# Attention 1 of a two-layer block: groups 1 to 7 project as three products of rounded halves, with one weight buffer

## The chip, the core and the metric

The program runs on one core of one Trainium2 chip. Its engines are PE (TensorE: matmuls, and PEld, the weight loads that run beside them), DVE (VectorE), ACT (ScalarE), POOL (GpSimd) and SP (SyncE, which issues the DMAs here). The metric is the time of one execution in microseconds (us), the median of several runs.

## What is computed

Two layers over 1024 tokens of width 256, all in fp32. In each layer the normalised tokens go through an attention and through a feed-forward network, whose result gates the attention. The change lies in the attention of the second layer ("attention 1"):

```python
xn = _layernorm(x, axis=-1)                  # 1024 tokens x 256
q = (x @ Wq.T + bq)...                       # 32 heads of 64; here x is xn
k = (x @ Wk.T + bk)...                       # 8 key heads of 64: 4 query heads share one
v = (x @ Wv.T + bv)...
q, k = apply_rope(q), apply_rope(k)
scores = einsum('bkgsd,bktd->bkgst', qg, k) * SCALE * key_weights
a = softmax(where(causal, scores, -inf))
o = einsum('bkgst,bktd->bkgsd', a, v)
return o @ Wo.T + bo
```

The reference passes batch 1 and S = 1024.

## The kernel before

Attention 1 is done in G1 = 8 groups, each with one key head and its HPG = 4 query heads. All engines walk through the same hand-written order: `step(i, p)` for group i, in it four heads hh = 0 to 3, in each head twelve slots c = 0 to 11, one for each causal piece of the scores. Steps 1 to 6 are a hardware loop of two steps per turn; p is the parity of the group. The order within a slot is that of the code, and each engine works strictly in its own order; semaphores tie the engines together.

In slot c of a head PE does `scores` (L1213 and L1215, three banks in turn), `maxima` for the head two ahead (L1229, two banks in turn), the pieces of `values` that the table VALUES gives (L1248, fp32), and in slots 8 to 11 the transposes of the next heads (L1284). ACT does `exps` (L1689), in slots 1 and 7 `copy_sums` (L1699), and the upper halves of the transposed queries (`upper_q`, L1713). DVE reduces the maxima (L1467, L1471), copies outputs in slots 1 and 7 (`copy_outputs`, L1517), scales a finished head in slot 10 (`scale`, L1528), and takes the lower halves (`lower_q` L1509, `lower_k` L1503). POOL masks the diagonal pieces (`keep`, L1820). The first `values` of a new half waits for both `copy_outputs` and `copy_sums` of the half before (semaphores `o_copied`, `sum_copied`).

Head 1 of each step (hh = PJ_HH = 1) also carries the projection of the next group: in slots 0 to 7 PE's `project` for token tile t = c (L1261), 2 fp32 matmuls over the two halves k of the 256 inputs, 384 columns each (4 heads, key, value). They go to a single PSUM bank, so `project(t + 1)` waits until DVE's `bias(t)` has emptied it (`biased`): L1482 writes the values V1, L1483 the rest RAW1. POOL's `swap` (L1808) and DVE's `rope` (L1493, L1497; two slots behind `bias`) rotate them into ROT1. In slots 8 and 10 PE turns the keys (L1272), and DVE's `lower_k` (L1503) is what the last `turn_q` of the head (L1284) waits for.

The group's weights WR1 and biases BR1 have two buffers (p). SP loads group i + 1 at the start of step i (`load_group`, L1028 to L1032); POOL scales them by the head's key weight at the start of head 0 of step i (`scale_weights`, L1794, L1798), ahead of that head's `keep`. Group 0 is projected earlier, in `begin`. The output weights `wo1` are loaded in two halves: into WO1A after step 0 (L1190), and over XNT, the transposed tokens, before step 7 (L1195).

Attention 0, which is not touched, already projects as three products of rounded halves: L732 on PE, with the halves of its weights made by ACT (L895) and DVE (L817). Tiles of type FR hold fp32 rounded for PE's fp32r product.

Of the kernel before, what the change touches and what calls it, by code (L numbers as in the profile page):

```python
# [5 lines left out]
F32 = mybir.dt.float32  # L6
# [8 lines left out]
P = 128  # L15
# [72 lines left out]
def build(nc, din, dout):  # L88
    with ExitStack() as ctx:
# [936 lines left out]
        def load_group(sp, g, p):  # L1026

            sp.dma_start(WR1[:, p], din["w1"][:, bass.ds(g * QKV, QKV)]  # L1028
                         .rearrange("(k p) n -> p k n", p=P)).then_inc(w1_loaded[p], 16)
            sp.dma_start(BR1[:, p, :], din["b1"][bass.ds(g, 1), :].to_broadcast([P, QKV])  # L1030
                         ).then_inc(w1_loaded[p], 16)
            sp.dma_start(KW[:, p, :], din["kw"][bass.ds(g, 1), :].to_broadcast([P, HPG])  # L1032
                         ).then_inc(w1_loaded[p], 16)

        QL = sb1("QL", [HD1 + 1, HPG, S], FR)
        KHL = sb1("KHL", [P, 2, S], FR)
        KH = sb1("KH", [HD1 + 1, 2, S], FR)
# [10 lines left out]
        MT = sb1("MT", [T, 2, P], FR)  # L1048
# [25 lines left out]
        wo1_loaded, w1_scaled, w1_link = (sem("wo1_loaded"), sem("w1_scaled"), sem("w1_scale_link"))  # L1074
        ones_set, o_scaled = sem("ones_set"), sem("o1_scaled")
# [15 lines left out]
        WO1 = [WO1A[:, c, :] for c in range(NPAIR // 2)] + [WO1B[:, c, :] for c in range(NPAIR // 2)]  # L1091
# [36 lines left out]
        PJ_HH = 1  # L1128
        ROPE_LAG = 2
# [4 lines left out]

        def head_at(i, p, hh, ahead):

            return HPG * i + hh + ahead, (hh + ahead) % HPG, (p + (hh + ahead) // HPG) % 2, i + (hh + ahead) // HPG

# [11 lines left out]
        with nc.Block() as block:  # L1150
            @block.sync
            def _(sp):
                def step(i, p):
# [35 lines left out]
                wo1 = din["wo1"].rearrange("(h p) n -> p h n", p=P)  # L1189
                sp.dma_start(WO1A[:], wo1[:, 0:NPAIR // 2, :]).then_inc(wo1_loaded, 16)  # L1190
# [3 lines left out]
                sp.wait_ge(biased, T * G1)  # L1194
                sp.dma_start(WO1B, wo1[:, NPAIR // 2:NPAIR, :]).then_inc(wo1_loaded, 16)  # L1195
# [8 lines left out]
            def _(pe):  # L1204
# [48 lines left out]
                def project(g, p, t):  # L1253
                    bank, banks = projection_bank(g, t)
                    if t == 0:
                        pe.wait_ge(w1_scaled, g + 1)
# [48 lines left out]
                def logits(t):  # L1305
                    pe.wait_ge(xn_copied, t // 2 + 1)
                    for k in range(KT):
                        nc.tensor.matmul(LOGITS1[:, t, :], XNT[:, k, t * P:(t + 1) * P],
# [3 lines left out]
                def ax(j):  # L1312
# [3 lines left out]
                    for k in range(KT):  # L1316
                        ins = nc.tensor.matmul(PS[:, B_M + j, :], F1[:, KT * D + k * P:KT * D + (k + 1) * P],
                                               XNT[:, k, j * 512:(j + 1) * 512], start=(k == 0), stop=(k == KT - 1))
# [19 lines left out]
                def ffn_base(t):  # L1338
                    pe.wait_ge(xn_copied, NT)
                    ge(pe, f_silu, t // 2 * 2 - 2)  # L1340
                    for k in range(KT):
                        nc.tensor.matmul(ffn_bank(t), XNT[:, k, t * P:(t + 1) * P], F1[:, k * D:(k + 1) * D],
# [589 lines left out]
```

## Time and profile before

| | us |
|---|---|
| median of 3 runs | 1431.97 (1431.12 to 1432.22) |
| the profiled execution | 1431.36 |
| its span on the core, first to last instruction | 1429.6 |
| granted TensorE clock, mean over the span | 0.988 of full speed |

| engine | busy us | share of the span |
|---|---|---|
| PE | 1353.5 | 95% |
| PEld | 1048.8 | 73% |
| DVE | 997.0 | 70% |
| ACT | 674.6 | 47% |
| POOL | 519.7 | 36% |

Attention 1's heads run from about 764 us to 1370 us. Busy shares are means over stages with different limits, so the argument goes by single heads. A matmul's end in the trace is modelled and matmuls overlap: cost is read from start to start. A bracket in a row is the engine's idle time before the instruction and what ended it.

### The profile page before, as it was taken

The numbers are of one execution on the slowest core, as the hardware profiler recorded it, in microseconds if no ns is written. First come the engines' busy times: TensorE is split into PE (matmuls) and PEld (weight loads), VectorE is DVE, ScalarE is ACT, GpSimd is POOL, SyncE is SP. The second block draws the span as 40 slices with busy tenths as digits, with TensorE's granted clock in tenths as the row PEclk, the third lists the DMA queues.
The fourth block names the chain that finished last, engine by engine and source line by source line (L and its number), as shares of the span: only waits on it lengthen the run. The fifth ranks groups of instructions, "written<-read, shape, count | busy, mean of one in ns | idle before, by whom it ended". The sixth has DMA issues, their size and how long they took to land. (4 is left out here: it accounts for less than half of the span.)

```text
span 1429.6 us, 25264 instructions
## 1 busy us (share of the span) xinstructions
PE 1353.5 (95%) x6899; PEld 1048.8 (73%) x6899; DVE 997.0 (70%) x2451; ACT 674.6 (47%) x1810; POOL 519.7 (36%) x1097
## 2 busy tenths in 40 slices
PE   4899999799999999999979999999999999999999
PEld 4678888699999999988756565656556555656577
DVE  5575555699999999982565867676776768676421
ACT  2334333366666666670025453545464555546410
POOL 2142221577777777741111223232213222231130
PEclk9999999899999999999989999999999999999999
DMA  6643430110100010001000020101000010101000
GB/s 197 151 132 101 115 100 0 34 35 17 33 21 29 27 22 28 6 2 47 4 1 18 16 62 9 33 16 33 16 26 18 12 32 15 32 8 53 17 23 22
DMA packets 48758, 55.83 MB, mean 39 GB/s; under 512 B 17720, under 2 KB 43408, under 8 KB 48688
## 3 DMA queue, kind: packets, MB, share of 16 engines
q1 hardware_dynamic: 48688, 55.04, 13.8%
q8 instruction: 26, 0.43, 0.1%
q14 instruction: 44, 0.36, 0.1%
HBM read 53.45 MB, written 1.31 MB: 38 GB/s over the span
## 5 line engine op out<-in xcount | busy, mean ns | idle before, releaser
L1689 ACT ACTIVATE PT<-PS 128x512 f32<-128x512 f32 (+3 forms) x384 | 185.3, 490 | 251.5 <-PE PS L1215 248.4
L1248 PE MATMUL PS<-PT,V 128*65 128x512 f32 (+3 forms) x768 | 290.0, 486 | 7.2 <-DVE BIG L1517 3.7
L1820 POOL TENSOR_SCALAR_AFFINE_SELECT PT<-PT 128x128 f32<-128x128 f32 x256 | 88.4, 352 | 350.8 <-ACT PT L1689 350.1
L1213 PE MATMUL PS<-QH,KHL 128*128 128x512 f32 (+3 forms) x384 | 199.0, 518 | 0.0
L1467 DVE CUSTOM_DVE_ANT_0 PS<-PS,MASKW 128x128 f32<-128x128 f32 (+3 forms) x256 | 126.0, 496 | 93.9 <-PE PS L1229 70.8
L1248 PEld LDWEIGHTS PS<-PT,V 128*65 128x65 f32 x768 | 98.4, 137 | 94.2 <-issue 45.7
L1229 PE MATMUL PS<-KHL,QH 128*128 128x512 f32 (+3 forms) x384 | 137.9, 360 | 8.5 <-DVE MN L1467 5.5
L1215 PE MATMUL PS<-QL,KH 65*128 65x512 f32 (+3 forms) x384 | 133.3, 348 | 0.0
L1808 POOL TENSOR_TENSOR TMP<-RAW,T 128x160 f32<-128x160 f32 x128 | 67.5, 549 | 162.6 <-DVE RAW L1483 98.5
L1471 DVE TENSOR_REDUCE MN<-PS 128x1 f32<-128x512 f32 x128 | 87.5, 683 | 30.7 <-PE PS L1229 30.7
L732 PE MATMUL PS<-WRH,XH 128*128 128x384 f32 x256 | 98.0, 383 | 3.7 <-DVE WRL L817 2.8
L1261 PE MATMUL PS<-WR,XNT 128*128 128x384 f32 x256 | 97.5, 507 | 4.1 <-DVE RAW L1483 4.0
L1213 PEld LDWEIGHTS PS<-QH,KHL 128*128 128x128 f32 x384 | 72.9, 190 | 37.2 <-issue 18.1
L625 DVE TENSOR_TENSOR BIG<-BIG 128x512 f32<-128x512 f32 x48 | 43.0, 895 | 80.3 <-ACT BIG L589 71.3
L1215 PEld LDWEIGHTS PS<-QL,KH 65*128 65x128 f32 x384 | 73.0, 190 | 30.2 <-issue 14.4
L927 ACT ACTIVATE PT<-PS 128x256 f32<-128x256 f32 (+1 forms) x128 | 47.2, 369 | 101.1 <-PE PS L762 100.5
L1713 ACT ACTIVATE QH<-PS 64x512 fp32r<-64x512 f32 x128 | 75.2, 587 | 34.0 <-PE PS L1284 32.2
L1229 PEld LDWEIGHTS PS<-KHL,QH 128*128 128x128 f32 x384 | 73.5, 192 | 23.1 <-DVE MN L1467 9.1
L732 PE MATMUL PS<-WRH,XL 128*128 128x384 f32 x256 | 87.5, 342 | 0.0
L589 ACT ACTIVATE BIG<-PS 128x512 f32<-128x512 f32 x48 | 28.7, 598 | 124.2 <-PE PS L554 124.2
L732 PE MATMUL PS<-WRL,XH 128*128 128x384 f32 x256 | 87.3, 341 | 0.0
L812 DVE TENSOR_TENSOR RAW<-PS,BR 128x384 f32<-128x384 f32 x128 | 70.2, 549 | 9.8 <-PE PS L732 8.9
(243 smaller groups left out, 3409.2 us busy)
## 6 DMA issues: line engine op xcount, KB each, us to landing
WR<-in_w SPq DMA_DIRECT2D x24, 384.0 KB, 3.3
ROWS<-reciprocals SPq DMA_DIRECT2D x32, 256.0 KB, 3.5
BIG<-routing_weights SPq DMA_DIRECT2D x16, 384.0 KB, 5.4
BR<-in_b SPq DMA_DIRECT2D x24, 192.0 KB, 3.4
BIG<-routing_weights SPq DMA_DIRECT2D x16, 256.0 KB, 4.9
BIG<-in_gate_t SPq DMA_DIRECT2D x8, 384.0 KB, 5.8
BIG<-in_up_t SPq DMA_DIRECT2D x8, 384.0 KB, 6.4
BIG<-in_down_t SPq DMA_DIRECT2D x8, 384.0 KB, 6.8
```

The lines of the kernel that those rows point to most:

```text
L732: ins = nc.tensor.matmul(PS[:, B_PJ + t % 2, 0:QKV], a[:, k, t * P:(t + 1) * P], w[:, p, k, :], start=(k == 0 and x == 0), stop=(k == KT - ...
L812: v.tensor_tensor(RAW[:, p, t, :], PS[:, B_PJ + t % 2, 0:QKV], BR[:, p, :], ALU.add).then_inc(biased, 1)
L1213: nc.tensor.matmul(bank, KHL[:, p, j * P:(j + 1) * P], QH[:, hh, first:first + w], start=True, stop=False)
L1215: ins = nc.tensor.matmul(bank, KH[:, p, j * P:(j + 1) * P], QL[:, hh, first:first + w], start=False, stop=True)
L1229: nc.tensor.matmul(bank, QH[:, hh, t * P:(t + 1) * P], KHL[:, p, first:first + w], start=True, stop=True).then_inc(m_scored, 1)
L1248: ins = nc.tensor.matmul(PS[0:HD1 + 1, B_O, first - half * 512:512], V1[:, p, j, :], PT[:, at:at + w], start=(j == 0), stop=end)
L1261: ins = nc.tensor.matmul(PS[:, bank, 0:QKV], XNT[:, k, t * P:(t + 1) * P], WR1[:, p, k, :], start=(k == 0), stop=(k == KT - 1))
L1467: v.tensor_tensor_reduce(out=bank, in0=bank, in1=MASKW[:, 512 - w:512], scale=-1.0, scalar=-FAR, op0=ALU.add, op1=ALU.min, accum_out=dst). ...
L1471: v.tensor_reduce(dst, bank, AX, ALU.max, negate=True).then_inc(m_reduced, 1)
L1689: nc.scalar.activation(PT[:, at:at + w], PS[:, B_ST + c % 3, 0:w], ACT.Exp).then_inc(expd, 1)
L1713: nc.scalar.activation(QH[rows, slot, b * 512:b * 512 + 512], PS[0:HD1, B_PJ if b else B_T, :], ACT.Copy).then_inc(q_upper, 1)
L1820: g_.affine_select(out=x, in_=x, pattern=[[1, P]], compare_op=ALU.is_ge, fill=zero, base=0, channel_multiplier=-1).then_inc(kept, 1)
```

## The change

For groups 1 to 7 `project` takes three fp32r products per k, x_up w_up + x_up w_low + x_low w_up, in place of one fp32 product. For that:

- X1H and X1L, halves of the tokens, are made once in step 0, head 0: ACT's `upper_x` in slots 1 and 3, DVE's `lower_x` in slots 3 and 5. XNT itself moves into a part of BIG that is free then.
- W1H and W1L, halves of a group's weights, are made in head 0 of each step 0 to 6: ACT's `upper_w` in slot 6, DVE's `lower_w` in slot 9.
- WR1 and BR1 have one buffer; `load_group` waits for `biased` of the group before.
- `wo1` is loaded in three parts: 10 of 16 rows into ROT1 in head 2 of step 7, 4 into T1 and 2 into WR1 before step 7. The load after step 0 is gone. MT moves into rows 96 to 103 of the tile that holds KH.

Group 0 still projects in fp32. The diff, cut to its core:

```diff
-        XNT = sb1("XNT", [P, KT, S])
-        WR1 = sb1("WR1", [P, 2, KT, QKV])
-        BR1 = sb1("BR1", [P, 2, QKV])
+        X1H = sb1("X1H", [P, KT, S], FR)
+        X1L = sb1("X1L", [P, KT, S], FR)
+        XNT = BIG[:].rearrange("p (k j s) -> p k j s", j=2, s=S)[:, 6:8, :, 0:512]
+        WR1 = sb1("WR1", [P, KT, QKV])
+        W1H = sb1("W1H", [P, KT, QKV], FR)
+        W1L = sb1("W1L", [P, KT, QKV], FR)
+        BR1 = sb1("BR1", [P, QKV])
...
-        WO1A = sb1("WO1A", [P, NPAIR // 2, D])
-        WO1B = XNT[:].rearrange("p k s -> p (k s)").rearrange("p (h n) -> p h n", n=D)
+        WO1A = ROT1[:].rearrange("p t n -> p (t n)")[:, 0:10 * D].rearrange("p (h n) -> p h n", n=D)
+        WO1B = T1[:].rearrange("p t n -> p (t n)")[:, 0:4 * D].rearrange("p (h n) -> p h n", n=D)
+        WO1C = WR1[:].rearrange("p k n -> p (k n)")[:, 0:2 * D].rearrange("p (h n) -> p h n", n=D)
...
+        SLOT_X = (1, 3)
+        SLOT_W = (6, 9)
...
+        def load_group(sp, g, p):
+            ge(sp, biased, T * g)
+            sp.dma_start(WR1[:], din["w1"][:, bass.ds(g * QKV, QKV)]
...
+                        if hh == 2 and isinstance(i, int) and i == G1 - 1:
+                            sp.wait_ge(q_turned, 2 * NHEAD)
+                            sp.dma_start(WO1A, wo1[:, 0:10, :]).then_inc(wo1_loaded, 16)
...
-                sp.dma_start(WO1A[:], wo1[:, 0:NPAIR // 2, :]).then_inc(wo1_loaded, 16)
...
-                sp.wait_ge(biased, T * G1)
-                sp.dma_start(WO1B, wo1[:, NPAIR // 2:NPAIR, :]).then_inc(wo1_loaded, 16)
+                sp.wait_ge(roped, T * G1)
+                sp.wait_ge(w1_split, G1 - 1)
+                sp.dma_start(WO1B, wo1[:, 10:14, :]).then_inc(wo1_loaded, 16)
+                sp.dma_start(WO1C, wo1[:, 14:16, :]).then_inc(wo1_loaded, 16)
...
                 def project(g, p, t):
...
+                            pe.wait_ge(x1_split, KT)
+                            pe.wait_ge(w1_split, g)
...
+                    terms = [(xn_tile, WR1)] if first else [(x1_upper_tile, W1H), (x1_upper_tile, W1L),
+                                                              (x1_lower_tile, W1H)]
                     for k in range(KT):
-                        ins = nc.tensor.matmul(PS[:, bank, 0:QKV], XNT[:, k, t * P:(t + 1) * P],
-                                               WR1[:, p, k, :], start=(k == 0), stop=(k == KT - 1))
+                        for n, (a, w) in enumerate(terms):
+                            ins = nc.tensor.matmul(PS[:, bank, 0:QKV], a(k, t), w[:, k, :],
...
+                def lower_x(k):
+                    dve.wait_ge(x1_upper, k + 1)
...
+                    v.tensor_tensor(low, XNT[:, k], up,
+                                    ALU.subtract).then_inc(x1_split, 1)
+
+                def lower_w(g):
+                    dve.wait_ge(w1_upper, g)
+                    v.tensor_tensor(W1L[:], WR1[:], W1H[:].bitcast(F32), ALU.subtract).then_inc(w1_split, 1)
...
+                            if hh == PJ_HH - 1 and isinstance(i, int) and i == 0 and c - 2 in SLOT_X:
+                                lower_x(SLOT_X.index(c - 2))
+                            if hh == PJ_HH - 1 and c == SLOT_W[1] and real(i + 1, G1):
+                                lower_w(i + 1)
...
+                def upper_w(g):
+                    act.wait_ge(w1_scaled, g + 1)
+                    nc.scalar.activation(W1H[:], WR1[:], ACT.Copy).then_inc(w1_upper, 1)
...
+                            if hh == PJ_HH - 1 and isinstance(i, int) and i == 0 and c in SLOT_X:
+                                upper_x(SLOT_X.index(c))
+                            if hh == PJ_HH - 1 and c == SLOT_W[0] and real(i + 1, G1):
+                                upper_w(i + 1)
```

## Rows read from the trace of the kernel before

**Rows 1.** Busy time by stretch (us, instructions), granted clock, DMA: head 0, head 1.

```profile
842.66:858.66 16.00, 15.68 (x71) 9.99 (x70) 10.59 (x27) 9.34 (x19) 4.93 (x12) 1.00 0.06 18
858.66:888.43 29.77, 28.27 (x111) 16.66 (x110) 23.61 (x62) 10.54 (x21) 10.56 (x24) 1.00 0.03 10
```

**Rows 2.** Timeline, DVE, head 1: start us, us, what [idle before <-releaser].

```profile
861.73 0.23 DVE L1482 TENSOR_TENSOR V<-PS,BR 128x64 f32<-128x64 f32 x1 [1.58 <-PE PS L1261]
...
864.00 0.23 DVE L1482 TENSOR_TENSOR V<-PS,BR 128x64 f32<-128x64 f32 x1 [0.66 <-PE PS L1261]
...
866.27 0.23 DVE L1482 TENSOR_TENSOR V<-PS,BR 128x64 f32<-128x64 f32 x1 [1.12 <-PE PS L1261]
...
868.88 0.22 DVE L1482 TENSOR_TENSOR V<-PS,BR 128x64 f32<-128x64 f32 x1 [0.39 <-PE PS L1261]
...
871.33 0.22 DVE L1482 TENSOR_TENSOR V<-PS,BR 128x64 f32<-128x64 f32 x1 [0.59 <-PE PS L1261]
...
873.75 0.23 DVE L1482 TENSOR_TENSOR V<-PS,BR 128x64 f32<-128x64 f32 x1 [0.27 <-PE PS L1261]
...
876.03 0.23 DVE L1482 TENSOR_TENSOR V<-PS,BR 128x64 f32<-128x64 f32 x1 [0.33 <-PE PS L1261]
...
878.92 0.23 DVE L1482 TENSOR_TENSOR V<-PS,BR 128x64 f32<-128x64 f32 x1
```

**Rows 3.** Timeline, PE, end of head 1: the transposes that wait for `lower_k`.

```profile
888.02 0.66 PE L1284 MATMUL PS<-ID,ROT 128*128 128x128 f32 x4 [0.87 <-DVE KHL L1503]
```

**Rows 4.** Timeline, PE, head 1: the first projection tile, four records in fp32.

```profile
860.23 1.46 PE L1261 MATMUL PS<-WR,XNT 128*128 128x384 f32 x4
```

**Rows 5.** Timeline, PE, attention 0: second and last of a tile's six products.

```profile
302.46 0.34 PE L732 MATMUL PS<-WRL,XH 128*128 128x384 f32 x1
...
303.16 0.33 PE L732 MATMUL PS<-WRH,XL 128*128 128x384 f32 x1
```

**Rows 6.** Lines L895 and L817 of attention 0: count, duration ns min/median/max, first and last start.

```profile
L895 ACT ACTIVATE WRH<-WR x16: 836/857/859, 251.5 to 580.6; 128x768 fp32r<-128x768 f32 x16
...
L817 DVE TENSOR_TENSOR WRL<-WR,WRH x16: 948/950/960, 252.3 to 590.6; 128x768 fp32r<-128x768 f32 x16
```

**Rows 7.** Timeline, ACT, head 0, slot 7: `exps` and `copy_sums`.

```profile
850.96 0.60 ACT L1689 ACTIVATE PT<-PS 128x512 f32<-128x512 f32 x1 [0.20 <-PE PS L1215]
851.59 0.59 ACT L1699 ACTIVATE ROWS<-PS 1x512 f32<-1x512 f32 x1
```

**Rows 8.** Timeline, PE, head 0, slot 9: `values` of the new half.

```profile
852.65 1.88 PE L1248 MATMUL PS<-PT,V 128*65 128x512 f32 x4
```

**Rows 9.** Timeline, DVE, head 0, slots 9 and 10.

```profile
853.92 0.68 DVE L1509 TENSOR_TENSOR QL<-PS,QH 64x512 fp32r<-64x512 f32 x1 [0.36 <-ACT QH L1713]
855.59 0.70 DVE L1467 CUSTOM_DVE_ANT_0 PS<-PS,MASKW 128x512 f32<-128x512 f32 x1 [0.99 <-PE PS L1229]
```

**Rows 10.** Timeline, POOL, head 1: two of the swaps.

```profile
875.44 1.01 POOL L1808 TENSOR_TENSOR TMP<-RAW,T 128x160 f32<-128x160 f32 x2 [1.41 <-DVE ROT L1497]
...
880.62 1.26 POOL L1808 TENSOR_TENSOR TMP<-RAW,T 128x160 f32<-128x160 f32 x2 [1.89 <-DVE ROT L1497]
```

**Rows 11.** Timeline, DVE, head 1: `rope` of two tiles.

```profile
876.57 0.48 DVE L1493 TENSOR_TENSOR ROT<-RAW,T 128x320 f32<-128x320 f32 x1
877.08 0.49 DVE L1497 TENSOR_TENSOR ROT<-ROT,TMP 128x320 f32<-128x320 f32 x1
...
880.87 0.62 DVE L1493 TENSOR_TENSOR ROT<-RAW,T 128x320 f32<-128x320 f32 x1
881.52 0.70 DVE L1497 TENSOR_TENSOR ROT<-ROT,TMP 128x320 f32<-128x320 f32 x1
```

**Rows 12.** Timeline, DVE, step 0, head 0, slots 5 to 7.

```profile
771.36 0.69 DVE L1471 TENSOR_REDUCE MN<-PS 128x1 f32<-128x512 f32 x1 [0.89 <-PE PS L1229]
772.49 0.43 DVE L1467 CUSTOM_DVE_ANT_0 PS<-PS,MASKW 128x256 f32<-128x256 f32 x1 [0.44 <-PE PS L1229]
```

**Rows 13.** Timeline, POOL, head 0: start of the weights' scaling.

```profile
842.67 0.21 POOL L1794 TENSOR_TENSOR KW<-KW,KC 128x4 f32<-128x4 f32 x1 [0.61 <-DMA KW<-in_kw]
```

More of the change, by code:

```diff
@@ L1024, in build @@
         t1_loaded = sem("t1_loaded")
[L1026 to L1033, printed above, removed]
         QL = sb1("QL", [HD1 + 1, HPG, S], FR)
         KHL = sb1("KHL", [P, 2, S], FR)
-        KH = sb1("KH", [HD1 + 1, 2, S], FR)
+        KEYS1 = sb1("KEYS1", [P, 2, S], FR)
+        KH = KEYS1[0:HD1 + 1]
+        MT = KEYS1[96:96 + T, 0, 0:2 * P].rearrange("t (s n) -> t s n", s=2)
         PT = sb1("PT", [P, 36 * P])
@@ L1090, in build @@
             sem("out1_stored"))
-        WO1 = [WO1A[:, c, :] for c in range(NPAIR // 2)] + [WO1B[:, c, :] for c in range(NPAIR // 2)]
+        WO1 = [w[:, c, :] for w, n in ((WO1A, 10), (WO1B, 4), (WO1C, 2)) for c in range(n)]
         n_link, xn_ready, xn_turned, xn_copied = (sem("ln1_link"), sem("ln1_ready"), sem("ln1_turned"),
@@ L1133, in build, with xn_tile, x1_upper_tile, x1_lower_tile @@
         SWAPS = 3
+        def load_group(sp, g, p):
+            ge(sp, biased, T * g)
+            sp.dma_start(WR1[:], din["w1"][:, bass.ds(g * QKV, QKV)]
+                         .rearrange("(k p) n -> p k n", p=P)).then_inc(w1_loaded[p], 16)
+            sp.dma_start(BR1[:], din["b1"][bass.ds(g, 1), :].to_broadcast([P, QKV])
+                         ).then_inc(w1_loaded[p], 16)
+            sp.dma_start(KW[:, p, :], din["kw"][bass.ds(g, 1), :].to_broadcast([P, HPG])
+                         ).then_inc(w1_loaded[p], 16)
         def head_at(i, p, hh, ahead):
             return HPG * i + hh + ahead, (hh + ahead) % HPG, (p + (hh + ahead) // HPG) % 2, i + (hh + ahead) // HPG
+        def xn_tile(k, t):
+            return XNT[:, k, t // NT, t % NT * P:(t % NT + 1) * P]
+        def x1_upper_tile(k, t):
+            return X1H[:, k, t * P:(t + 1) * P]
+        def x1_lower_tile(k, t):
+            return X1L[:, k, t * P:(t + 1) * P]
         def projection_bank(g, t):
@@ L1152, in _ @@
             def _(sp):
+                wo1 = din["wo1"].rearrange("(h p) n -> p h n", p=P)
                 def step(i, p):
@@ L1254, in project @@
                     bank, banks = projection_bank(g, t)
+                    first = isinstance(g, int) and g == 0
                     if t == 0:
-                        pe.wait_ge(w1_scaled, g + 1)
+                        if first:
+                            pe.wait_ge(w1_scaled, 1)
+                        else:
+                            pe.wait_ge(x1_split, KT)
+                            pe.wait_ge(w1_split, g)
                         ge(pe, q_split, 2 * (HPG * (g - 1) + PJ_HH + HEADS_Q))
                     ge(pe, biased, T * g + t + 1 - banks)
+                    terms = [(xn_tile, WR1)] if first else [(x1_upper_tile, W1H), (x1_upper_tile, W1L),
+                                                              (x1_lower_tile, W1H)]
                     for k in range(KT):
-                        ins = nc.tensor.matmul(PS[:, bank, 0:QKV], XNT[:, k, t * P:(t + 1) * P],
-                                               WR1[:, p, k, :], start=(k == 0), stop=(k == KT - 1))
+                        for n, (a, w) in enumerate(terms):
+                            ins = nc.tensor.matmul(PS[:, bank, 0:QKV], a(k, t), w[:, k, :],
+                                                   start=(k == 0 and n == 0),
+                                                   stop=(k == KT - 1 and n == len(terms) - 1))
                     ins.then_inc(projected, 1)
@@ L1317, in ax @@
                         ins = nc.tensor.matmul(PS[:, B_M + j, :], F1[:, KT * D + k * P:KT * D + (k + 1) * P],
-                                               XNT[:, k, j * 512:(j + 1) * 512], start=(k == 0), stop=(k == KT - 1))
+                                               XNT[:, k, j], start=(k == 0), stop=(k == KT - 1))
                     ins.then_inc(f_ax, 1)
@@ L1498, in rope @@
                         .then_inc(roped, 1)
+                def lower_x(k):
+                    dve.wait_ge(x1_upper, k + 1)
+                    x = (X1L[:, k, :], X1H[:, k, :].bitcast(F32))
+                    low, up = (y.rearrange("p (j n) -> p j n", j=2) for y in x)
+                    v.tensor_tensor(low, XNT[:, k], up,
[3 more added lines that the diff above has]
+                    v.tensor_tensor(W1L[:], WR1[:], W1H[:].bitcast(F32), ALU.subtract).then_inc(w1_split, 1)
                 def lower_k(g, p, b):
@@ L1700, in copy_sums, with upper_x @@
                                          ACT.Copy).then_inc(sum_copied, 1)
+                def upper_x(k):
+                    act.wait_ge(f_sum, T)
+                    nc.scalar.activation(X1H[:, k, :].rearrange("p (j n) -> p j n", j=2), XNT[:, k], ACT.Copy).then_inc(x1_upper, 1)
+                def upper_w(g):
+                    act.wait_ge(w1_scaled, g + 1)
+                    nc.scalar.activation(W1H[:], WR1[:], ACT.Copy).then_inc(w1_upper, 1)
                 def upper_k(g, p, b):
@@ L1795, in scale_weights @@
                     pool.wait_ge(w1_link, g + 1)
-                    for cols in [WR1[:, p, k, 0:NQ] for k in range(KT)] + [BR1[:, p, 0:NQ]]:
+                    for cols in [WR1[:, k, 0:NQ] for k in range(KT)] + [BR1[:, 0:NQ]]:
                         x = cols.rearrange("p (h d) -> p h d", d=HD1)
```

15 lines of the change are left out of this document (7 added, 8 removed).

## The prediction

> **What bounds the kernel now.** I read three views, in this order. First the busy time by stretch, which cuts a step of attention 1 into its heads [rows 1]: head 0 takes 16.00 us with PE busy 15.68, and head 1, which also projects the next group, takes 29.77 with PE busy 28.27 and DVE 23.61. The granted clock is 1.00 in both, the upper level of 2.4 GHz. So PE sets the pace of the heads without a projection. In head 1 two engines are near their limit, and a busy share can't say which one decides; the second view does. It is DVE's timeline at the eight `bias` operations of head 1 [rows 2]. Before each of the first seven DVE is idle, for 1.58, 0.66, 1.12, 0.39, 0.59, 0.27 and 0.33 us, and each time the projection (L1261) ends the wait: up to there PE is the slower of the two. Before the eighth there is no idle time. From the seventh `bias` on DVE is the slower one, until the transposes at 888.02, which stood 0.87 us idle for DVE's `lower_k` [rows 3]. The reader should see this turn-over inside one head; it decides how much of a faster projection counts. The third view is PE's timeline of a projection, before and in attention 0, for the price of a tile.
>
> **The projection itself.** Because there is one PSUM bank, tiles run as a ring: product on PE, `bias` on DVE, next product. In fp32 a tile's four records take 1.46 us from the first start to the last end [rows 4]. Attention 0 runs the very product that the change adds, same 384 columns, same three terms, same two k: the second to the last of its six records start 0.70 us apart in four steps, 0.175 each, and the last takes 0.33 [rows 5]. Six in a row thus take 5 x 0.175 + 0.33 = 1.21 us from the first start to the last end, weight loads included, as these ran with theirs. (The first record of that tile starts early behind short transposes, a matter of the modelled start, so I leave it out.) The saving is 1.46 - 1.21 = 0.25 us per tile. (The granted clock is 0.988 of full speed as a mean over the whole span, so both stages ran at the upper level.)
>
> For tiles 0 to 6 each such 0.25 brings the next `bias` forward by as much, provided that DVE had at least 0.25 us of idle time there. It had: the smallest is 0.27 [rows 2]. PE's other work in the slot moves along with it. Tile 7 gains nothing, as `bias(7)` waits for DVE's own queue; what follows up to `lower_k` is DVE's work and keeps its length. PE has the 0.87 us [rows 3] and its own 0.25 there in hand. The sum is 7 groups x 7 tiles x 0.25 = 12.2 us. Bounds: eight tiles would give 14.0; five, if DVE takes over at the tight 0.27 already, 8.75.
>
> **Halves of the weights, seven times, in head 0.** Attention 0 shows both operations in their size: ACT 0.86 us, DVE 0.95 us [rows 6]. `upper_w` comes behind `exps` of slot 6, in ACT's queue ahead of `exps` of slot 7, `copy_sums` and the exps of slots 8 and 9. ACT had 0.20 us idle before 850.96; `copy_sums` ended at 851.59 + 0.59 = 852.18 [rows 7], and the `values` that need it began at 852.65 [rows 8]. Moved by 0.86 - 0.20 = 0.66, it ends at 852.84, and with the small delay of a semaphore `values` starts some 0.2 us late. If ACT overlaps the start of one instruction with the end of the other, nothing is late. Bounds 0 to 0.27 per group; I take 0.15, together 1.0 us. Scores hardly mind, as they have three banks. `lower_w` in slot 9 stands in DVE's queue ahead of `lower_q`; DVE was idle 0.36 and 0.99 us around that one [rows 9], 1.35 together, and 0.95 fits. I cost it at nothing; without this cover it would be 0.95 a group.
>
> **Halves of the tokens, once, in step 0.** Sizes scaled from [rows 6] by 1024/768: 1.14 us on ACT and 1.27 on DVE, twice each. DVE has idle times of 0.89 and 0.44 us there [rows 12]; `lower_x(1)` follows the reduction that ends at 772.05, so the one at 772.49 starts about 0.8 late, and `maxima`, with two banks, feels part of it. I take 0.4 us; the bounds are 0 and 2.5 (both DVE operations in full).
>
> **A shared way to SBUF.** `rope` reads two SBUF tiles while POOL swaps. Where they overlap, both get longer: the L1493 at 880.87 took 0.62 instead of 0.48 and the L1497 behind it 0.70 instead of 0.49 [rows 11], beside a swap of 1.26 us instead of 1.01 [rows 10]. The swap that began at 875.44 ended at 876.45, 0.12 us ahead of the L1493 at 876.57. When the tiles close up by 0.25, this and its like begin to overlap. From nothing to one pair as at 880.87 in each group (0.14 + 0.21): 0 to 0.35; I take 0.1, nearer to no overlap, because the overlap is 0.13 at most: 0.7 us together. The Trainium skill ("SBUF — State Buffer", section "Who interferes with whom") states that a VectorE instruction with two SBUF inputs and a GpSimd one that reads SBUF exclude each other for the whole instruction; the lengthened rows agree in kind, and by that rule the time would be the 1425.4 us of the second rival below.
>
> **Buffers and loads.** `load_group` now waits for the group before to be through `bias`. That happens at the end of head 1, and SP comes to the load after head 3's work, so the wait has long been met and nothing queues behind it. POOL begins to scale the weights at 842.67 [rows 13], while the slot of `upper_w` comes at 850.96 - 0.20 = 850.76 [rows 7]. The load of output weights after step 0 no longer stands ahead of group 2's weights (POOL waited 0.61 us there [rows 13], off the path). The new load in head 2 of step 7 waits for turns that ended two heads before, is issued behind that head's reciprocals with about half a head left until the next transfer, and the final product comes two heads later: nothing. The other two replace one of a larger size. I take 0 for all of it, with that 0.61 us as the bound either way.
>
> **The sum.** -12.2 + 1.0 + 0.4 + 0.7 = -10.1 us. From the profiled execution, 1431.36, that makes 1421.3; the median of the runs shown is 0.6 higher, so 1421.3 to 1421.9, and I say 1421.6. About 0.2% (2.9 us) is what a measurement of this kernel can tell from no change.
>
> **Rivals.**
> 1. DVE's queue closes up behind the faster ring, tile 7 counts as well, and nothing is lost elsewhere: 1431.4 - 14.0 = 1417.4. For it: DVE's queue moves forward too. Against it: no idle time before `bias(7)` [rows 2]. Chance 0.08.
> 2. DVE takes over early. The earlier L1493s run into POOL's swaps and wait them out, and the tiles with 0.27 and 0.33 us of room lose theirs: five tiles count, and 7 x 0.2 = 1.4 us (of the 0.35 above) go to the swaps: -8.75 + 1.0 + 0.4 + 1.4 = -5.95, 1425.4. For it: the lengthened rows [rows 10, 11]. Against it: the overlaps are short. Chance 0.20.
> 3. The change doesn't do what it says: head 1 follows DVE's queue in all of its tiles, and only the costs remain, 1431.4 + 2.1 = 1433.5. Against it: seven waits, each ended by L1261 [rows 2]. Chance 0.05.
> 4. Slower: the halves have no cover in head 0, where PE is busy 15.68 of 16.00 us [rows 1]. Standing in the in-order queues of ACT and DVE ahead of what PE waits for, they come in full: 7 x (0.86 + 0.95) + 2 x (1.14 + 1.27) = 17.5 us against 12.2, which gives 1436.7. It decides from the point at which a group pays more than 12.2/7 = 1.74 us for its halves. Against it: 1.35 us of idle DVE at the very place [rows 9], and `copy_sums` with 0.47 us in hand [rows 7, 8]. Chance 0.05.
>
> **How the numbers follow.** The forecast, seven tiles and costs within their bounds, has 0.62 and reaches from 1419 (no costs) to 1425. To leave out no more than 2 in 10 the range takes in the first rival and the second: 1417 to 1427. Rivals 1 and 2 and the forecast are faster by over 0.2% (0.90), rival 3 is within it (0.05), rival 4 slower (0.05).
>
> **What would show it.** Right: in the profile after, L1261 has six records per tile some 0.175 us apart; head 1 lasts 28.0 to 28.1 us instead of 29.77; DVE's idle time before the first seven `bias` is shorter by 0.25 each and still there; tile 7 has none; the wait for `lower_k` stays near 0.9. Head 0 lasts 16.0 to 16.3 us, with a small wait of `values` for ROWS (L1699's line). Wrong: idle times before `bias` that vanish from tile 4 or 5 on (rival 2), lengthened L1493 in most tiles, a wait for the lower halves (X1L, W1L) at the first product of a group, head 0 at 17 us or more (rival 4). A product pitch other than 0.175, or more weight-load idle time between the six, would break the first step.

## The result and the profile after

The changed kernel takes 1425.0 us, the median of seven runs (1419.1 to 1426.7), beside 1431.1 us for the kernel before in seven runs of the same chip: a ratio of 0.9954, 95% interval 0.9937 to 0.9971. That is 6.1 us less, where 10.1 were forecast. The time lies within the range, 3.4 us above the forecast; two of the places where it went were not in the sum at all.

| | before | after |
|---|---|---|
| profiled execution, us | 1431.36 | 1426.46 |
| its span | 1429.6 | 1424.7 |
| PE busy | 1353.5 | 1343.0 |
| DVE busy | 997.0 | 1005.2 |
| ACT busy | 674.6 | 684.6 |

In these executions the first scores of attention 1 begin anywhere from 759.2 to 766.8 us after the start, whatever the kernel, as the stage ahead varies. So below I compare lengths from the first `scores` of one head to those of the next, taken from PE's timeline; they agree to some 0.05 us from step to step.

First, step 1's four heads by busy time in stretches; columns are those of [rows 1], which has heads 0 and 1 of before.

```profile
841.08:857.18 16.10, 15.78 (x72) 9.91 (x70) 11.50 (x28) 10.08 (x20) 4.39 (x11) 1.00 0.06 18
857.18:885.27 28.09, 26.34 (x127) 18.94 (x126) 23.63 (x62) 10.66 (x21) 10.62 (x24) 1.00 0.04 11
885.27:901.33 16.06, 15.49 (x72) 9.92 (x71) 11.26 (x28) 10.64 (x21) 3.00 (x8) 1.00 0.07 19
901.33:917.24 15.91, 15.72 (x72) 9.90 (x70) 10.99 (x29) 9.46 (x19) 3.33 (x10) 1.00 0.19 57
```

Head 1 is 28.09 us instead of 29.77, with PE 1.93 us less busy and DVE as busy as it was. Head 0 is 0.10 longer. Head 2, which took 15.85, is 0.21 longer.

Second, DVE's timeline at the eight `bias` operations (L1512 now), which answers [rows 2].

```profile
860.01 0.22 DVE L1512 TENSOR_TENSOR V<-PS,BR 128x64 f32<-128x64 f32 x1 [1.35 <-PE PS L1290]
...
862.03 0.23 DVE L1512 TENSOR_TENSOR V<-PS,BR 128x64 f32<-128x64 f32 x1 [0.42 <-PE PS L1290]
...
864.06 0.23 DVE L1512 TENSOR_TENSOR V<-PS,BR 128x64 f32<-128x64 f32 x1 [0.87 <-PE PS L1290]
...
866.43 0.23 DVE L1512 TENSOR_TENSOR V<-PS,BR 128x64 f32<-128x64 f32 x1 [0.16 <-PE PS L1290]
...
868.65 0.22 DVE L1512 TENSOR_TENSOR V<-PS,BR 128x64 f32<-128x64 f32 x1 [0.35 <-PE PS L1290]
...
870.83 0.23 DVE L1512 TENSOR_TENSOR V<-PS,BR 128x64 f32<-128x64 f32 x1
...
872.85 0.22 DVE L1512 TENSOR_TENSOR V<-PS,BR 128x64 f32<-128x64 f32 x1
...
875.77 0.23 DVE L1512 TENSOR_TENSOR V<-PS,BR 128x64 f32<-128x64 f32 x1
```

Each idle time is shorter by 0.23 to 0.27; the one of 0.27 is used up, the one of 0.33 falls to 0.08, too little for a bracket, and the eighth tile had none to give. The sum of the eight fell from 5.0 to 3.3 us, which is the 1.7 by which the head got shorter.

Third, PE's timeline: a projection tile [rows 4, 5], and the wait for `lower_k` [rows 3].

```profile
858.67 0.42 PE L1290 MATMUL PS<-W1H,X1H 128*128 128x384 f32 x1
858.93 0.33 PE L1290 MATMUL PS<-W1L,X1H 128*128 128x384 f32 x1
859.09 0.34 PE L1290 MATMUL PS<-W1H,X1L 128*128 128x384 f32 x1
859.27 0.35 PE L1290 MATMUL PS<-W1H,X1H 128*128 128x384 f32 x1
859.46 0.34 PE L1290 MATMUL PS<-W1L,X1H 128*128 128x384 f32 x1
859.63 0.34 PE L1290 MATMUL PS<-W1H,X1L 128*128 128x384 f32 x1
...
884.86 0.66 PE L1314 MATMUL PS<-ID,ROT 128*128 128x128 f32 x4 [0.88 <-DVE KHL L1544]
```

From the second record to the sixth it is 0.70 us in four steps, 0.175 each, as attention 0 had them. The wait for `lower_k` stays at 0.88.

Now the places that cost. Head 2 first: ACT's timeline in the kernel before and in the changed one, from the same slot on, and PE's wait there.

```profile
889.94 0.60 ACT L1689 ACTIVATE PT<-PS 128x512 f32<-128x512 f32 x1
890.43 0.25 ACT L1694 ACTIVATE MT<-PS 8x128 fp32r<-8x128 f32 x1
890.59 0.46 ACT L1689 ACTIVATE PT<-PS 128x384 f32<-128x384 f32 x1
891.08 0.59 ACT L1699 ACTIVATE ROWS<-PS 1x512 f32<-1x512 f32 x1
```

```profile
886.78 0.60 ACT L1734 ACTIVATE PT<-PS 128x512 f32<-128x512 f32 x1
887.40 0.26 ACT L1739 ACTIVATE KEYS<-PS 8x128 fp32r<-8x128 f32 x1
887.69 0.49 ACT L1734 ACTIVATE PT<-PS 128x384 f32<-128x384 f32 x1
888.21 0.59 ACT L1744 ACTIVATE ROWS<-PS 1x512 f32<-1x512 f32 x1
...
888.94 1.04 PE L1270 MATMUL PS<-PT,V 128*65 128x512 f32 x2 [0.46 <-ACT ROWS L1744]
```

The copy of the turned maxima into MT (`copy_maxima`) used to begin 0.49 us behind the `exps` ahead of it, before that one's end, and the next `exps` 0.16 behind the copy. Now it begins at 0.62, past the end, and the next one 0.29 behind. `copy_sums` comes 0.3 late, and the late `values` wait for it 0.46 us; in the kernel before they waited 0.26, for DVE's `copy_outputs`.

The larger loss is at the turns of the hardware loop, of which there are two. Busy time by stretch of the last head of a turn and the first of the next: both turns of the kernel after, with the 3.4 us behind the first pause of PE.

```profile
977.46:994.11 16.65, 16.23 (x72) 9.90 (x70) 11.34 (x29) 9.46 (x19) 3.87 (x11) 1.00 0.20 54
994.11:1013.30 19.19, 17.05 (x70) 11.02 (x70) 11.35 (x27) 10.09 (x20) 3.92 (x10) 0.91 0.06 17
997.30:1000.70 3.40, 3.40 (x13) 2.85 (x12) 1.12 (x4) 1.43 (x4) 0.29 (x1) 0.51 0.00 0
1133.58:1150.43 16.85, 16.22 (x71) 9.92 (x70) 11.33 (x29) 9.46 (x19) 4.08 (x11) 1.00 0.20 53
1150.43:1169.24 18.81, 17.11 (x69) 10.57 (x70) 11.22 (x27) 10.08 (x20) 3.71 (x10) 0.91 0.06 17
```

The same of the kernel before, first turn:

```profile
981.87:997.80 15.93, 15.74 (x72) 9.93 (x70) 10.86 (x29) 9.34 (x19) 3.17 (x10) 1.00 0.19 55
997.80:1014.96 17.16, 15.72 (x71) 9.98 (x70) 10.83 (x27) 9.45 (x19) 4.66 (x11) 1.00 0.07 17
```

A turn took 33.1 us (33.2 at the second) and now takes 35.8 and 35.7. The timelines at the turn, PE and DVE of the kernel after, then of the one before:

```profile
994.11 0.49 PE L1235 MATMUL PS<-QH,KHL 128*128 128x512 f32 x1 [0.23 <-issue]
...
996.67 0.30 DVE L1497 CUSTOM_DVE_ANT_0 PS<-PS,MASKW 128x128 f32<-128x128 f32 x1 [2.77 <-issue]
...
997.15 1.40 PE L1270 MATMUL PS<-PT,V 128*65 128x256 f32 x4 [2.14 <-issue]
```

```profile
1001.05 0.30 DVE L1467 CUSTOM_DVE_ANT_0 PS<-PS,MASKW 128x128 f32<-128x128 f32 x1 [2.76 <-issue]
...
1001.46 0.44 PE L1229 MATMUL PS<-KHL,QH 128*128 128x384 f32 x1 [1.22 <-DVE MN L1467]
```

Before, DVE stood for 2.76 us at its own turn, with no releaser in the trace, and PE waited 1.22 us for its maxima. After, PE itself stands for 2.14 us, not for any other engine, and behind it the granted clock is 0.51, the lower level of 1.2 GHz, for 3.4 us. (At the second turn the row of this pause, 1.70 us, names POOL's `keep`. In the kernel before, the same `values` start at 998.72, ahead of that `keep` at 999.48, so they don't need it.) PE's instruction queue tells why PE stood; the pages' DMA part, before and after:

```profile
q8 instruction: 26, 0.43, 0.1%
```

```profile
q8 instruction: 45, 0.74, 0.2%
```

These are fetches of 16 KB of PE's instructions. In the kernel before, the loop's first pass (steps 1 and 2) has six of them, and none happens between 978 and 1310 us: the loop's body stays with the engine. In the kernel after it is fetched again on every pass, eight or nine fetches each, four of them between 989.6 and 1001.4 us. One of them starts at 994.38, just behind the first `scores` of the new pass, and takes 1.4 us; PE's pause begins at 995.01.

The account, in us, by sums of head lengths: seven heads 1 -11.5, five heads 0 away from the turns +0.6, seven heads 2 +1.4, the two turns +5.2, the rest -0.1: -4.4 of the -4.9 by which the span fell, with -0.5 ahead of the first scores. (The 6.1 of the medians has an interval from 4.2 to 9.0.) Of the 5.2 us at the turns, 0.2 is what head 0 pays elsewhere too, so 5.0 is the turns' own.

### The profile page after: what moved, and what is told of

Its sections match the earlier page's. It is cut to its first block and busy times, and to the rows that moved or that the text cites. A ratio compares the mean times of both kernels' runs of the same rounds, so it can differ in the third digit from the quotient of the medians.

```text
span 1424.7 us, 25527 instructions
## 1 busy us (share of the span) xinstructions
PE 1343.0 (94%) x7011; PEld 1065.2 (75%) x7011; DVE 1005.2 (71%) x2460; ACT 684.6 (48%) x1819; POOL 521.3 (37%) x1097
## 5 line engine op out<-in xcount | busy, mean ns | idle before, releaser
L1235 PE MATMUL PS<-QH,KHL 128*128 128x512 f32 (+3 forms) x384 | 183.0, 477 | 0.7 <-issue 0.7
L1237 PE MATMUL PS<-QL,KEYS 65*128 65x512 f32 (+3 forms) x384 | 133.9, 349 | 0.0
L1501 DVE TENSOR_REDUCE MN<-PS 128x1 f32<-128x512 f32 x128 | 87.5, 684 | 28.2 <-PE PS L1251 28.2
L1237 PEld LDWEIGHTS PS<-QL,KEYS 65*128 65x128 f32 x384 | 73.6, 192 | 22.8 <-issue 14.6
L773 PE MATMUL PS<-PT,RAW 128*128 128x128 f32 x480 | 74.7, 275 | 2.1 <-ACT PT L928 2.1
```

The source lines that it names most:

```text
L773: nc.tensor.matmul(out, RAW[:, p, t - 1 + a, 2 * HD0:3 * HD0], PT0[:, t % 2, a * P:(a + 1) * P], start=(a == (0 if t else 1)), stop=False)
L1235: nc.tensor.matmul(bank, KHL[:, p, j * P:(j + 1) * P], QH[:, hh, first:first + w], start=True, stop=False)
L1237: ins = nc.tensor.matmul(bank, KH[:, p, j * P:(j + 1) * P], QL[:, hh, first:first + w], start=False, stop=True)
L1501: v.tensor_reduce(dst, bank, AX, ALU.max, negate=True).then_inc(m_reduced, 1)
```

## The experiments

My theory after the result: the projection saves what was forecast, and the two turns and head 2 take back 6.6 us. Rivals for the turns: a stall of the added waits or of the single buffer, or of DVE.

**PE's loop written out, in the changed kernel and in the one before.**

```diff
-                with pe.Fori(1, G1 - 2, 2) as i:
+                for i in range(1, G1 - 2, 2):
                     step(i, 1)
                     step(i + 1, 0)
```

> The changed kernel with PE's hardware loop over steps 1 to 6 written out; the other engines keep their loops. In the changed kernel the two turns of the loop cost PE 3.8 and 3.7 us against 1.2 and 1.3 before (heads 3 and 0 on either side of a turn, against the same heads elsewhere). Theory A, PE fetches its instructions anew at each turn because the longer body no longer stays in its store: without turns the jump back is gone, so 5.0 us go if the other engines' turns still cost 1.2 each, and 7.5 if not: 1417.5 to 1420, and no half clock at the turns. Theory B, the single buffers make PE wait for weights or for a load where the loop turns: the same waits stand in the written-out order, 1425, unchanged.

> The kernel before with PE's hardware loop written out, nothing else. Theory A: the body of before stays in PE's store (PE's instruction queue moves nothing from 1001 us to 1309 us), so a turn costs little: 0 to 2.5 us less, 1428.6 to 1431.1. Against the written-out changed kernel this is the change without its loop: by the steps of the prediction 10.1 us, by theory B 6. Theory B: 1431, unchanged.

Measured: 1422.1 us for the one, ratio 0.994 (0.9921 to 0.996), and 1429.8 for the other, ratio 1.0004 (0.9993 to 1.0016). In the changed kernel the turns went to 33.2 and 33.5 us, with the clock at its upper level; in the one before they stayed at 33.1 and 33.1. PE's queue went from 26 packets to 36 in the kernel before, so it is PE's instructions that it carries. So in the profiled runs PE's loop costs the changed kernel some 4.8 us at the turns and cost the kernel before nothing; the added waits and the single buffer stand in the written-out order too. The 1.2 us per turn that both keep is not from PE's loop. The time fell by less than expected, to 1422.1 and not to 1417.5 to 1420; the medians hold the scatter ahead of the first scores. Between the two kernels written out, the change is worth 7.7 us in the medians and 8.8 in head lengths, where the prediction's steps give 10.1.

**Padding and shifting the body with no-operations.** Four `pe.nop` behind each projection tile of the kernel before; 128 of them ahead of the loop of the changed one.

> The kernel before with four empty instructions of PE behind each projection tile, 64 in the loop's body, as many as the change adds there as matmuls and weight loads. Theory A: the body is as long as the changed one, so the turns cost what they cost there, 2.5 us more each: 1436, with instruction traffic through all turns. Theory B: an empty instruction costs PE next to nothing, 1431 to 1432.

> The changed kernel with 128 empty instructions of PE ahead of its loop, none inside. The body keeps its length and only lies otherwise against the blocks of 256 instructions (16 KB) in which the trace shows them fetched. Theory A1, the length alone decides: 1425, unchanged. Theory A2, the number of blocks that the body touches decides: it may touch one less, and the turns cost what they cost before, 1420. Theory B: 1425.

Measured: 1430.2 us, ratio 1.0001 (0.9988 to 1.0015), and 1424.8 us, ratio 0.9967 (0.9953 to 0.9982). PE's stream in the padded program has 2084 instructions, as many as without: the no-operations were dropped when it was built. Both runs are repeats of their originals and say nothing on the body. As a repeat the second is of use: its second turn took 17.05 + 17.84 us with no fall of the clock. So had one turn each of two later runs, with 33.8 and 35.2 us: fetching without the fall makes a turn of 33.8 to 35.2 us.

**Padding with real matmuls.**

```diff
+                    nc.tensor.matmul(PS[:, bank, 0:1], XNT[:, 0, t * P:(t + 1) * P],
+                                     WR1[:, p, 0, 0:1], start=True, stop=True)
                     for k in range(KT):
                         ins = nc.tensor.matmul(PS[:, bank, 0:QKV], ...
```

> The kernel before with one more full-precision matmul of a single column ahead of each projection tile, overwritten by the tile itself: with its weight load and its passes it lengthens PE's loop body by as many records as the change does (64 a turn, where the length counts), and does nothing else. (The earlier padding with no-operations left PE's instruction stream at 2084 rows, as it was: the no-operations are not in the program, so that run and the shifted one were repeats of their originals.) Theory (length of PE's body): the queue fetches through the loop and the two heads around each turn go from 33.2 to 35 to 37 us, 4 to 7 us in all; the eight small matmuls add 0.1 to 0.2 us each to head 1, which PE binds, 0.8 to 1.6 us a head and 6 to 11 us in all; time 1440 to 1447 us. Rival (the length is not the cause): the turns stay at 33.2 us, head 1 alone grows, 1436 to 1441 us.

Measured: 1445.2 us, ratio 1.0091 (1.0069 to 1.0112). The time is the one expected, the reason isn't. Head 1 took 31.4 us, 1.6 more, and the turns 34.8 and 34.7. But PE's queue was quiet from 993 to 1341 us, with 27 packets in all. The first turn by stretch, with the 3.4 us of lower clock last:

```profile
987.97:1003.89 15.92, 15.73 (x71) 9.92 (x70) 10.84 (x29) 9.35 (x19) 3.16 (x10) 1.00 0.21 56
1003.89:1022.75 18.86, 17.36 (x72) 10.87 (x70) 10.83 (x27) 9.46 (x19) 4.66 (x11) 0.91 0.05 15
1009.50:1012.90 3.40, 3.40 (x8) 2.02 (x7) 0.88 (x5) 0.60 (x1) 0.00 (x0) 0.50 0.02 1
```

One turn of the loop has 1632 matmul, weight-load and sequencer records of PE here, exactly as many as in the changed kernel, and nothing is fetched again. So the number of instructions in the body is not by itself what makes it fall out. What the turns lost here, 1.6 us each, is the clock alone: 0.50 for 3.4 us from some 5 us behind the turn on, at which PE had stood for 1.29 us.

**The third product left out.** `terms` without `(x1_lower_tile, W1H)`.

> The changed kernel with its loops kept, with the third product left out (the lower half of xn times the upper half of the weights), so part of the computation is missing. It takes two weight loads and two matmuls from each tile, 64 records from a turn of PE's loop, and so brings the body back to the length of before. Theory (the two turns are dear because PE's loop body has grown past what stays resident): PE's instruction queue is quiet inside the loop again, the two heads around a turn take about 33.2 us instead of 35.7 to 35.8, which is 5 us less; head 1 falls from 28.09 to some 27.0 us (two matmuls less per tile, as far as DVE has idle time before its bias, of which the changed kernel shows 3.3 us per head 1, none of it at tile 5). Time 1411 to 1414 us. Rival (the turns are dear for another reason, such as the added waits or the single weight buffer): the turns stay at 35.7 us and the time is 1416 to 1419 us. If DVE already bounds head 1, it stays at 28.0 us and the time is 1419 to 1421.

Measured: 1411.5 us, ratio 0.987 (0.9854 to 0.9887), with PE's queue quiet in the loop (1568 records a turn, as before). The turns took 34.9 and 33.1 us, the first with the clock at half for 3.4 us. Head 1 by stretch:

```profile
851.32:877.73 26.41, 23.90 (x111) 16.17 (x110) 23.58 (x62) 10.67 (x21) 11.14 (x24) 1.00 0.05 12
```

Head 1 is 1.68 us shorter again, where I had expected 1.1: of DVE's idle time ahead of `bias`, 3.3 us, 1.6 remained, all of it ahead of the first three tiles, and from the fourth `bias` on DVE has no wait for a product. The ring shortened by the sum of its waits; I had counted tile by tile. The 64 `rope` pairs took 68.9 us together here, against 66.4 in the changed kernel, so the price of closing up begins to show.

**The projection in full precision, all else as changed.**

```diff
-                    terms = [(xn_tile, WR1)] if first else [(x1_upper_tile, W1H), (x1_upper_tile, W1L),
-                                                              (x1_lower_tile, W1H)]
+                    terms = [(xn_tile if first else (lambda k, t: x1_upper_tile(k, t).bitcast(F32)), WR1)]
```

> The changed kernel with everything in place, halves, waits, buffers and tiles, but the projection of groups 1 to 7 again as one full-precision product, of the upper half of xn and the whole weights (so the lower half of xn is left out of the result). It takes step 1 of the prediction away and leaves the rest. Theory (the projection alone pays, 1.7 us a head 1, and the body of PE's loop is short again): head 1 at 29.75 to 29.85 us, head 0 at 16.1 and head 2 at 16.02 to 16.06 us as in the changed kernel, PE's queue quiet in the loop, the two heads at each turn at 33.2 to 34.9 us; the sum of the heads is 2.1 to 2.6 us above that of the kernel before where the clock holds at the turns, so 1432 to 1435 us. Rival (part of head 1's gain came from the single buffers or the moved tiles): head 1 at 29.5 us or less.

Measured: 1434.4 us, ratio 1.0032 (1.0021 to 1.0042): slower than before.

```profile
860.06:889.82 29.76, 28.25 (x111) 16.63 (x110) 23.60 (x62) 10.66 (x21) 10.54 (x24) 1.00 0.04 10
```

Head 1 is back at 29.76, heads 0 and 2 keep the lengths of the changed kernel, the turns are at 33.2 and PE's queue is quiet, with the single buffers and the added waits in place. So the whole gain is the projection's, and the halves, the buffers and the moved tiles cost 2.2 us (sum of the heads against the kernel before; 3.8 in the medians).

**The weights' halves made once only.** `upper_w` and `lower_w` for group 1 alone.

> The changed kernel with the weights rounded into halves for group 1 alone; groups 2 to 7 project with group 1's halves (their own weights are loaded and scaled but not used, so part of the computation is missing). It takes ScalarE's and VectorE's two instructions out of head 0 of steps 1 to 6. Theory (these two cost head 0 its 0.1 us): head 0 of steps 1 to 6 falls from 16.11 to 16.00 us, head 2 stays at 16.02 to 16.06 us, PE's body is as long as it was and the turns stay dear; 0.6 us in all, 1424 to 1425 us. Rival (head 0's 0.1 us comes from a tile that was moved, the keys or xn): head 0 stays at 16.10 us.

Measured: 1423.3 us, ratio 0.9942 (0.9922 to 0.9962). Groups 2 to 7 project with the halves of group 1 here. Head 0 of steps 1 to 6 is 16.01 to 16.04 us where it is no part of a turn, so most of its 0.1 us is these two operations. The turns (35.8 and 33.8) went on fetching.

**MT in a tile of its own.**

```diff
-        KEYS1 = sb1("KEYS1", [P, 2, S], FR)
-        KH = KEYS1[0:HD1 + 1]
-        MT = KEYS1[96:96 + T, 0, 0:2 * P].rearrange("t (s n) -> t s n", s=2)
+        KH = sb1("KH", [HD1 + 1, 2, S], FR)
+        MT = sb1("MT", [T, P], FR)
...
-                    ge(act, m_loaded, 16 * (h - 1))
+                    ge(act, m_loaded, 16 * h)
```

> The changed kernel with the turned maxima (MT) in a tile of their own from partition 0, in one buffer, instead of partitions 96 to 103 of the keys' tile. Theory (ScalarE's copy of them no longer overlaps with the exponentials around it when it writes at partition 96, which puts off the copy of the sums and with it the late values of head 2): the copy's pitch to its neighbours shrinks by 0.2 us or more, PE's wait for the sums in head 2 goes from 0.46 back to about 0.26 us, head 2 from 16.02 to 16.06 back to 15.85 us, seven times, and the time falls by 1.4 to 2 us against the changed kernel, to some 1423 us. Rival (head 2 is longer for another reason: the moved keys, or the sharing of the port): head 2 stays at 16.02 to 16.06 us and the time at 1424 to 1425 us.

Measured: 1425.1 us, ratio 0.9955 (0.9938 to 0.9972). The medians don't show the gain (1423 was expected), as the turns (35.8 and 35.2 us here) and the start of the stage scatter by more. The heads do: head 2 is 15.82 to 15.86 us in all seven steps. ACT and PE in head 2:

```profile
889.89 0.60 ACT L1733 ACTIVATE PT<-PS 128x512 f32<-128x512 f32 x1
890.39 0.25 ACT L1738 ACTIVATE MT<-PS 8x128 fp32r<-8x128 f32 x1
890.54 0.46 ACT L1733 ACTIVATE PT<-PS 128x384 f32<-128x384 f32 x1
...
891.85 0.62 PE L1269 MATMUL PS<-PT,V 128*65 128x512 f32 x1 [0.26 <-DVE BIG L1557]
```

The overlap is back, and with it the old wait of 0.26 us for `copy_outputs`. Whether the partition or the shared tile undid it, this run alone doesn't part, since it changes both. Other copies in the changed kernel do. The upper halves of the keys go to the same tile, at partition 0:

```profile
881.34 0.60 ACT L1759 ACTIVATE KHL<-PS 64x512 fp32r<-64x512 f32 x1 [2.46 <-PE PS L1302]
881.84 0.58 ACT L1760 ACTIVATE KEYS<-PS 64x512 fp32r<-64x512 f32 x1
```

**DVE's loop written out, PE's kept; all five; PE's and DVE's with MT in its own tile.** The edit is that of the first experiment, for the engines named.

> The changed kernel with VectorE's loop written out, PE's kept. Theory (a turn has two separate causes: VectorE's own turn, which puts off its first maxima and with them PE by 1.2 us, and PE's body being fetched anew): VectorE's idle time of 2.7 us ahead of its maxima is gone, PE's idle time of 1.7 to 2.1 us with no releaser in the trace stays, the head before each turn stays at 16.6 to 17.0 us, PE's queue goes on fetching inside the loop, and the two heads at a turn take 33.9 to 35.5 us (35.7 with both loops, 33.2 to 33.5 with PE's written out); time 1422 to 1425 us. Rival (PE's stall is a consequence of VectorE's): the two heads fall to 32.0 to 32.3 us and the time to 1417 to 1419 us.

> The changed kernel with the loop of every engine written out, not only PE's. Theory (the 1.2 to 1.5 us that were left at each turn with PE's loop written out are the other engines' loops turning): the two heads at each turn take 15.93 and 16.1 to 16.15 us as in every other group, and the time is 2.6 us below that with PE's loop alone written out, about 1419 to 1420 us (ratio 0.992 to the kernel before). Rival (straight code is fetched too late on an engine with little instruction memory, or the rest of the turn is no loop's): the two heads stay at 17.3 and 17.5 us or other heads grow, 1422 us or more.

> The changed kernel with PE's and VectorE's loops written out and the turned maxima in a tile of their own from partition 0. Theory (the three losses found are separate and add up: PE's body, VectorE's turn, the copy to partition 96; and the 0.37 us by which head 1 grew with all five loops written out belongs to ScalarE, GpSimd or SyncE): the two heads at a turn take 32.0 us, head 2 15.85 us, head 1 28.1 to 28.2 us, the sum of the heads 579 us against 588 of the changed kernel; span 1416 to 1417 us, time 1417 to 1419 us, ratio to the kernel before 0.991. Rival (VectorE's straight code is what slowed head 1): head 1 at 28.45 us, time 1420 us.

With DVE's alone: 1429.0 us, ratio 0.9986 (0.9974 to 0.9998), where 1422 to 1425 was expected: some 4 us slower than the changed kernel, of which seven longer heads 1 (below) are 1.9 and the rest isn't accounted for. DVE's pause of 2.7 us is gone, PE's own of 1.7 stays, and the turns are no shorter than in the changed kernel (35.9 and 35.4 us):

```profile
979.34:996.39 17.05, 16.19 (x72) 9.89 (x70) 11.45 (x29) 9.46 (x19) 4.28 (x12) 1.00 0.20 53
996.39:1015.24 18.85, 17.04 (x70) 10.95 (x70) 11.35 (x27) 10.09 (x20) 3.49 (x9) 0.91 0.05 16
```

So PE's stall is not a consequence of DVE's, and DVE's turn hid behind it. With all five: 1420.4 us, ratio 0.9925 (0.9908 to 0.9941), turns at 32.1 us. The three edits together are the fastest that computes all: 1416.4 us, ratio 0.9911 (0.9893 to 0.9928), step 1 and the first turn:

```profile
837.18:853.32 16.14, 15.77 (x72) 9.91 (x70) 11.48 (x28) 9.97 (x20) 4.42 (x11) 1.00 0.07 17
853.32:881.76 28.44, 26.38 (x127) 18.92 (x126) 23.63 (x62) 10.54 (x21) 10.63 (x24) 1.00 0.04 11
881.76:897.59 15.83, 15.46 (x73) 9.90 (x71) 11.23 (x28) 10.39 (x21) 3.00 (x8) 1.00 0.08 19
...
973.95:989.89 15.94, 15.75 (x71) 9.93 (x70) 10.97 (x29) 9.34 (x19) 3.17 (x10) 1.00 0.20 56
989.89:1006.02 16.13, 15.76 (x71) 9.92 (x70) 11.68 (x28) 9.97 (x20) 4.62 (x11) 1.00 0.06 18
```

Turns and head 2 are as expected, and the time is below the 1417 to 1419 expected, with a start of the stage at 759.8 us. Head 1 is as the rival had it: 28.44 us instead of 28.1 to 28.2, and so in all three kernels with DVE's loop written out (28.38 to 28.51), while PE's alone makes it 28.14 to 28.17. It is DVE's straight code that goes with those 0.3 us; DVE's operations in head 1 last as long as with the loop (26.77 and 26.78 us), and its idle time ahead of `bias` is 0.36 us longer. The timelines show where: with DVE's loop `bias` begins 0.03 to 0.04 us behind the end of its product, in all of the first seven tiles, and in straight code 0.10 to 0.14. Why the wait is answered later there isn't settled.

## Why the prediction was right where it was, and wrong where it wasn't

- **The projection: right.** 0.25 a tile, tiles 0 to 6, none for tile 7: 11.5 us by the heads (1.65 to 1.70 in steps 1 to 6, 1.42 in step 0), where the prediction has 12.2 less 0.7 for the shared way, 11.5. The run in full precision took it all away again. That the idle time ahead of each of the first seven `bias` would remain was too much: it is used up at the sixth and nearly at the seventh, which the prediction had named as a sign of rival 2. It cost nothing here, as the ring carries the saving on.
- **Halves of the weights: right in kind, a little too dear.** 0.10 to 0.11 a group in steps 1, 2, 4 and 6, forecast 0.15. The cover for `lower_w` held. `upper_w` overlapped with the `exps` on both sides of it, so it put off less than its 0.86.
- **Halves of the tokens: too dear.** Head 0 of step 0 grew by 0.14 in all; 0.4 for these and 0.15 for the weights were forecast.
- **A shared way to SBUF: as forecast.** All 64 `rope` pairs (L1523, L1527) last 66.4 us together instead of 65.7, 0.7 more. By the rule of the Trainium skill that the prediction names ("SBUF — State Buffer", section "Who interferes with whom") the time would have been 1425.4. That is nearly the measured one, but not for that reason: the rows got no longer than this.
- **Buffers and loads: the step that failed.** "I take 0 for all of it" weighed transfers and waits, and not where the moved tiles lie. MT's new place, at partition 96, cost 0.2 us in each head 2, 1.4 us; the run with MT in its own tile gave all of it back.
- **The sum lacked a term.** It counted what PE does in a head and not the program that PE has to hold. The change adds two matmuls and two weight loads to each of the 16 tiles of a loop turn (1568 records become 1632), and the body falls out of what stays with the engine. Why this body does so is open, since one of the same length stayed. That is 5.0 us more at the two turns, with the clock's fall in it; 4.8 went when PE's loop was written out. Nothing in [rows 1 to 13] shows it, but the trace of before holds the signs: head 0 takes 1.2 us longer at its two turns than elsewhere, and PE's instruction queue is silent from 978 to 1310 us, so that the loop's body was held and could be lost.
- **The rivals.** None happened. The second has the time (1425.4), but DVE did not take over early.
- **The range: held by luck.** It reached up to 1427 for the second rival's sake, and what filled it was 6.4 us that the sum did not have, less some 0.7 us of halves that came cheaper.

The Trainium skill ("Advanced Engine Details and Errata", section "ISA Cache") gives TensorE 128 KB in lines of 16 KB, or 256 instructions; the Trainium skill's page "Runtime: NRT & Kernel Launch", section "Instruction fetch mechanics", has a taken branch wait for the fetch where its target isn't held. The trace of the changed kernel agrees with the size of a packet, 16 KB with some 256 records of PE from one to the next, and with a pause just behind the branch. By those figures, an estimate, 1632 records are 6.4 of eight lines, so the body's length alone would not fill them.

What parts the kernels in the traces is the loop's first pass. The five whose body stays fetch six packets in it, the run padded with matmuls among them, and the five whose body goes fetch eight (one of each five is a repeat). That the place where the body begins against the 16 KB blocks decides, and not its length, would fit, but the run that was to move the beginning moved nothing, so this is argued and not shown.

## What to carry to other kernels

When a change adds instructions to a hardware loop, price the loop's turn too: look at the engine's instruction queue in the profile, ahead of the loop and within it, and at the heads on both sides of a turn. When a tile is moved to make room, look at what its writer overlaps with where it was. And measure by stretches from one mark to the next: changes of 1 to 2 us that the medians of whole runs did not resolve stood out to 0.05 us in the lengths of single heads.
